# The low half of each W bank on GpSimd, and part of the one-hot scaling on VectorE

### Which function is being tuned?

```python
x = x + gnn(layernorm(x), edge_weight, bias, stack([src, dst]))
x = x + ffn(layernorm(x)[None], router_w, w1, b1, w2, b2)[0]

def gnn(x, nnz_weight, bias, edge_index):      # x: 1250 x 1024
    row, col = edge_index
    W = zeros((1024, 1024)).at[row, col].add(nnz_weight)
    return x @ W.T + bias

def ffn(x, ...):                               # 8 experts, top 2, hidden 512
    router_logits = einsum('bth,eh->bte', x, router_w)
    ...                                        # gelu(x w1 + b1) w2 + b2, mixed by softmax of the top 2
```

### Which lines change?

GpSimd does the subtraction of each bank's low half, behind and between its copies of the codes (`codeW`), four banks after them. The groups 12, 16, ... 40 are the ones where `on_vector` is true: for these VectorE scales three of the four chunks by the high part in one multiplication, from a table `whiD` that it writes once, and ScalarE, after a wait for that, scales the fourth.

```diff
+def on_vector(g):
+    return g >= FILLS and g % 4 == 0
...
+        whiD = sb("whiD", [P, NCHX, 2], F16)
...
             pool.wait_ge(S["wtab_done"], 1)
-            plain, _ = windows_plain(pool)
+            def take_low(b):
+
+                pool.wait_ge(S["whigh_done"], b + 1)
+                pool.tensor_tensor(stage[:, b % 4, :, 1, :], tsum[:, b % 2].rearrange("p (w n) -> p w n", n=P),
+                                   stage[:, b % 4, :, 0, :], ALU.subtract).then_inc(S["wlow_done"], 1)
+
+            plain, other = windows_plain(pool)
             with pool.If(plain):
                 for j in range(WINS // 8):
                     for k, first in enumerate(windows_of(pool, j)):
                         w = 8 * j + k
                         pool.tensor_copy(codeW[:, GRP * w:GRP * w + GRP, :], codeD[:, bass.ds(first, GRP), :]
                                          ).then_inc(S["codeW_done"], 1)
+                        if w % BANKW == BANKW - 1 and w // BANKW >= 4:
+                            take_low(w // BANKW - 4)
+                for b in range(BANKS - 4, BANKS):
+                    take_low(b)
...
-            def scale_group(g):
+            def scale_group(g, skip=0):
...
-                for k in range(GRP):
+                for k in range(skip, GRP):
                     ins = act.activation(hot4[:, k, :], hot4[:, k, :], ACT.Copy, scale=w4[:, k:k + 1])
                 ins.then_inc(S["hoth_done"], 1)
...
                     for g in range(scaled, groups_for(min(b + 1, BANKS - 1))):
-                        scale_group(g)
+                        if on_vector(g):
+                            act.wait_ge(S["hotv_done"], sum(map(on_vector, range(g + 1))))
+                        scale_group(g, GRP - 1 if on_vector(g) else 0)
...
             c_edge.inc(dve.tensor_copy(whi[:], whi16))
...
+            c_edge.inc(dve.tensor_copy(whiD[:], whi16.unsqueeze(2).to_broadcast(pair)))
...
+            def high_group(g):
+
+                c = GRP * g
+                dve.wait_ge(S["hotl_done"], g + 1)
+                three = hot[:, 0, c:c + GRP - 1, :].rearrange("p c (n t) -> p c n t", t=2)
+                by = whiD[:, c:c + GRP - 1, :].unsqueeze(2).to_broadcast([P, GRP - 1, P // 2, 2])
+                dve.tensor_tensor(three, three, by, ALU.mult).then_inc(S["hotv_done"], 1)
...
                 for b in range(BANKS):
-                    if b >= 3:
-                        take_low(b - 3)
                     if b >= 2:
                         take_sum(b - 2)
                     code_bank(b)
...
                         hot_group(g + 1)
                         low_group(g)
                         done = g + 1
+                        if on_vector(g):
+                            high_group(g)
-                take_low(BANKS - 3)
                 for b in (BANKS - 2, BANKS - 1):
                     take_sum(b)
-                    take_low(b)
```

More of the change, by code:

```diff
@@ L235, in build_program @@
         for name in """k32_in consts_in edges_in biases_in ffn_bias_in pads_set codes_set quant_done edges_turned
-                       wtab_done range_turned range_done range_row hot_done hotl_done hoth_done
+                       wtab_done range_turned range_done range_row hot_done hotl_done hoth_done hotv_done
                        code1h_done code1h_used bank_done codeW_done plow_done tsum_done whigh_done wlow_done dve_passed pool_passed act_passed sp_passed
@@ L477, in _ @@
                                          ).then_inc(S["codeW_done"], 1)
+                        if w % BANKW == BANKW - 1 and w // BANKW >= 4:
+                            take_low(w // BANKW - 4)
+                for b in range(BANKS - 4, BANKS):
+                    take_low(b)
+            with pool.If(other):
+                for b in range(BANKS):
+                    take_low(b)
             pool.wait_ge(S["lists_set"], 16)
@@ L901, in take_sum @@
                                   ALU.add).then_inc(S["tsum_done"], 1)
[L903 to L907, removed]
             def low1(t, h):
@@ L947, in _ @@
                         take_sum(b - 1)
-                        take_low(b - 1)
                 take_sum(BANKS - 1)
-                take_low(BANKS - 1)
             dve.wait_ge(S["biases_in"], 16)
```

### What did one profiled run look like?

How to read it: one execution, slowest core, us unless ns; L and a number is a source line. 1 busy time by engine, 2 the same in 40 slices (tenths; PEclk the granted TensorE clock), 3 DMA queues, 4 the chain that set the end, 5 groups by cost and what they waited for, 6 DMA issues and landing times.

```text
span 598.1 us, 11064 instructions
## 1 busy us (share of the span) xinstructions
PE 468.1 (78%) x2629; PEld 246.3 (41%) x2630; DVE 350.3 (59%) x676; ACT 248.3 (42%) x390; POOL 185.4 (31%) x407
## 2 busy tenths in 40 slices
PE   1157876769988889306899999999999999999830
PEld 0134543325544444203355455454454545555410
DVE  4959993338777766551565837657384673844400
ACT  0659991124333333201544636256272552722200
POOL 5573001244555555420122232124222332232120
PEclk9998997779999999756799999999999999999975
DMA  4202323777878885305575976949769597345566
GB/s 155 36 12 70 101 72 102 250 219 219 231 213 210 211 247 145 141 5 208 175 216 153 282 204 197 314 115 312 167 209 305 129 308 177 71 87 116 139 155 198
DMA packets 41182, 102.83 MB, mean 172 GB/s; under 512 B 8988, under 2 KB 17934, under 8 KB 40974
## 3 DMA queue, kind: packets, MB, share of 16 engines
q1 hardware_dynamic: 27694, 69.84, 36.5%
q0 software_dynamic: 9280, 31.50, 24.0%
q10 hardware_dynamic: 4176, 1.11, 0.9%
HBM read 75.12 MB, written 28.42 MB: 173 GB/s over the span
## 4 chain that ended last, share of the span: by engine, by line
PE 41%; DVE 16%; DMA 14%; issue 10%; POOL 8%; ACT 5%; SPq 2%; POOLq 1%; ACTq 0%; DVEq 0%
PE psW L1325 16%; PE psA L1348 15%; DMA arena<-rows,gidx 10%; PE psT L1168 4%; PE psW L1185 3%; DVE bn L718 2%; DMA xin<-x 2%; POOL nwt L434 2%; DVE xTs L883 2%; DVE xTs L911 2%; POOL nwt L433 1%; DMA acc<-xb,dest_i 1%; DVE arena L1025 1%; PE psW L1335 1%; ACT xTs L536 1%
## 5 line engine op out<-in xcount | busy, mean ns | idle before, releaser
L1325 PE MATMUL psW<-arena,xTs 128*128 (+1 forms) x576 | 132.7, 388 | 3.7 <-DVE xTs L1093 3.6
L1348 PE MATMUL psA<-arena,xTs 128*128 (+1 forms) x576 | 128.2, 379 | 1.7 <-DVE xTs L1120 1.7
L1325 PEld LDWEIGHTS psW<-arena,xTs 128*128 128x128 f16 x576 | 56.5, 100 | 69.9 <-issue 7.5
L1348 PEld LDWEIGHTS psA<-arena,xTs 128*128 128x128 f16 x576 | 56.2, 98 | 64.5 <-DVE xTs L1120 1.9
L1209 PE MATMUL psA<-arena,xTs 128*128 128x512 f16 x240 | 60.7, 405 | 11.7 <-DVE xTs L911 9.1
L513 POOL DMA_INDIRECT acc<-xb,dest_i x24 | 42.1, 1754 | 83.2 <-ACT xb L673 83.2
L1133 DVE SCALAR_TENSOR_TENSOR arena<-staging,arena 128x1024 f32 x56 | 65.4, 1219 | 1.7 <-issue 1.2
L673 ACT ACTIVATE xb<-xln,ents 128x1024 f32<-128x1024 f32 x24 | 27.5, 1145 | 86.6 <-DMA acc<-xb,dest_i 35.0
L682 ACT ACTIVATE arena<-staging 128x1024 f32 (+1 forms) x56 | 54.5, 1046 | 20.4 <-PE psA L1348 13.2
L1209 PE MATMUL psW<-arena,xTs 128*128 128x512 f16 x240 | 55.9, 386 | 7.9 <-DVE xTs L911 7.9
L1185 PE MATMUL psW<-arena,xTs 128*128 x256 | 38.4, 300 | 19.8 <-issue 17.8
(11 more groups left out here) (158 smaller groups left out, 589.4 us busy)
## 6 DMA issues: line engine op xcount, KB each, us to landing
staging<-w1u SPq DMA_DIRECT2D x32, 512.0 KB, 5.2
staging<-w2u SPq DMA_DIRECT2D x32, 512.0 KB, 5.9
xb<-bias SPq DMA_DIRECT2D x10, 512.0 KB, 6.0
xb<-x POOLq DMA_DIRECT2D x10, 512.0 KB, 5.8
acc<-arena SPq DMA_DIRECT2D x10, 512.0 KB, 3.7
rows<-staging SPq DMA_DIRECT2D x10, 512.0 KB, 5.6
out<-acc SPq DMA_DIRECT2D x9, 512.0 KB, 5.7
arena<-staging SPq DMA_DIRECT2D x64, 64.0 KB, 2.4
```

What stands on the lines that cost most here:

```text
L1325: ins = pe.matmul(psH, xsT[:, part, k, :], slot[:, wpart, k // 2, cols], start=(k == 0 and part == 0 and wpart == 0), stop=(k == KB - 1 an ...
L1348: ins = pe.matmul(psA[:, b, :], hT[:, part, f, :], slot[:, wpart, 4 + f, b * HALF:(b + 1) * HALF], start=(f == 0 and part == 0 and wpart = ...
```

### What were the times without the change?

| what | value |
|---|---|
| time, median of 3 runs | 600.21 us (598.29 to 600.37) |
| the profiled execution's own time | 599.96 us |
| span of its records | 598.1 us |
| mean granted TensorE clock | 0.925 of full speed |
| busy, share of the span | PE 78%, VectorE 59%, ScalarE 42%, GpSimd 31% |
| busy from 50 to 90 us (40 us) | VectorE 37.99, ScalarE 37.37, PE 30.46, GpSimd 0.00 us |

### What did the forecast say?

VectorE was taken to bound the middle of building W, ScalarE's scalings the chain after 82.86 us. Gains of 3.8 us less 0.7 made 3.1 us, so 600.2 becomes 597.1 us, range 593.0 to 601.3.

### Did it help?

The edit cost 1.2% of the run time.

The changed kernel takes 606.99 us (604.72 to 608.41, 4 runs) against 599.99 us for the kernel before: ratio 1.0119, 95% interval [1.0077, 1.0161]. It is slower by 7.0 us, and 597.1 us was predicted. The profiled execution took 605.81 us, its span 604.0 us.

A forecast was written before the change was run, and what follows sets the result against it.

The forecast's parts named there:

- What bounds the stage: Middle of building W, about 61 to 78 us: the chain of waits never leaves VectorE, 3.60 us per bank.
- The term that failed: VectorE's path while W is built: five subtractions less new multiplications gain 2.2 us, two early subtractions 1.0 us.
- The size of GpSimd's subtraction: Last bank's low half on GpSimd: 0.43 us for 512 elements, twice that plus 0.2 us fixed, 1.1 us.
- ScalarE's scalings on the path: Chain after 82.86 us, on ScalarE: about two of twelve scalings, 0.25 us each, go away, 0.6 us gained.
- eight multiplications and 24 scalings given up: While W is built: VectorE gets eight three-chunk multiplications, about 0.31 us each, 2.5 us in all; ScalarE loses 24 scalings.
- VectorE's copy of the new table: At the start, on VectorE: copying the table costs an estimated 0.3 us.
- The last bank: End of building W: VectorE's 0.70 us subtraction at 94.56 us becomes GpSimd's at 1.1 us, 0.4 us more.
- The way to a slower time: Banks of W: GpSimd's subtraction over 2.5 us makes ScalarE lose some 0.4 us per bank, about 603 us; slower 0.16.

### Why was the prediction wrong?

The prediction was 597.1 us, 3.1 us faster; the kernel became 7.0 us slower, 606.99 us. The main cause: GpSimd's subtraction is not done beside VectorE's work but in place of it. While it reads SBUF, a VectorE operation with two SBUF inputs stands still until it ends: 0.41 us became 1.37 us. With GpSimd busy as long, but only writing, the whole change took 595.97 us, ratio 0.9955 [0.9932, 0.9978]; with the subtraction its ratio is 1.0119 [1.0077, 1.0161]. About 9.8 us lie between the two. These two kernels differ in GpSimd's arithmetic, too. That the reading counts is seen from what is held: of VectorE's operations those with both inputs in SBUF, and of GpSimd's also its copies, which read and calculate nothing, but not the counter writes.

- What bounds the stage. VectorE was named as the engine that sets the pace in the middle of W, 3.60 us per bank. (That distance was read between two pieces of the chain of waits, and the piece at 68.61 us starts 0.08 us after its subtraction; from subtraction to subtraction, 68.53 to 72.21 us, it is 3.68.) This held, and it is why the standstills are paid in full: with one more GpSimd subtraction per bank that nobody waits for, the kernel before took 608.72 us in place of 598.97.
- The term that failed. "five subtractions between 61 and 78 us, 0.60 us each, less about 0.16 us per bank for the new multiplications, make 2.2 us", and 1.0 us for two earlier ones. These took VectorE's 0.60 us per bank for gone and GpSimd's time for free. In fact VectorE's standstills, for which the sum had no term, took by its means from 31 to 101 us (1413 for 1214 ns in 15 operations, 566 and 565 for 415 in 25 each, 522 for 358 in 6), 3.0 + 3.8 + 3.8 + 1.0 = 11.5 us. The 16 subtractions had given back 11.0 us, and six new multiplications took 2.1 us. So VectorE had 2.6 us more among the banks instead of less, and the last bank left PSUM 4.1 us later; the other 1.5 us were not traced.
- The size of GpSimd's subtraction. It was put at 1.1 us from a counter write of 8192 elements in 6954 ns; undisturbed ones take 1.15 us. The size was right, in part by luck: the doubling for two inputs was a guess, and a counter write of 512 elements took 0.56 us, not the 0.43 that went into it. What the subtraction does to its neighbour was missing.
- ScalarE's scalings on the path, 0.6 us gained. Two scalings of 0.25 us, on which the term stood, are 0.5 us. The prediction counted eight multiplications and 24 scalings given up; the trace has six and 18, since the last groups are not built. And without the GpSimd part, VectorE's multiplications alone made the kernel 2.7 us slower (601.7 us, ratio 1.0045 [1.0024, 1.0066]). They are a gain only once VectorE has room: where GpSimd merely writes, the kernel went from 1.0006 to 0.9955 of the time before when they were added.
- VectorE's copy of the new table, 0.3 us lost. It took 0.34 us.
- The last bank, 0.4 us lost. GpSimd's subtraction is longer by that much (1.15 against 0.69 us), but SyncE's next load went out 5.1 us late, 1.0 us more than the last bank. Putting the last two subtractions back on VectorE gained nothing (607.25 us): it did not shorten the stretch from the last bank's copy to that load, which took 9.25 us in place of 8.83, and 7.80 in the kernel before.
- The way to a slower time, 603 us. It feared that the two engines hinder each other, rightly, but by a subtraction of over 2.5 us for which ScalarE waits. The subtraction took 1.27 us in the mean, and the trace lists no wait of ScalarE for it. The 317 ns of GpSimd's copies, a mean, already held the same standstill from the other side. In the kernel before, a copy takes 0.19 us by itself, but 1.13 and 0.40 us beside VectorE operations of 1.22 and 0.41 us with both inputs in SBUF; beside VectorE's sum with an input in PSUM two copies take 0.31 us. VectorE's operations kept their length beside these short copies, so its half of the hindrance was not to be seen there. From the timeline before:

```profile
33.29 0.19 POOL L476 COPY codeW<-codeD 128x8 int16 x1 [0.56 <-issue]
...
42.38 1.22 DVE L883 TENSOR_TENSOR xTs<-staging,codeW 128x2048 f16<-128x2048 int16 x1
42.51 1.13 POOL L476 COPY codeW<-codeD 128x8 int16 x1
...
44.52 0.41 DVE L804 TENSOR_TENSOR arena<-arena,wloD 128x512 f16<-128x512 f16 x1
44.58 0.40 POOL L476 COPY codeW<-codeD 128x8 int16 x1
...
45.45 0.68 DVE L900 TENSOR_TENSOR xb<-psW,xb 128x512 f32<-128x512 f32 x1
45.52 0.31 POOL L476 COPY codeW<-codeD 128x8 int16 x2
```

The Trainium skill states this rule in "SBUF — State Buffer", section "Who interferes with whom": "A DVE instruction with two SBUF inputs contends with a GpSimd instruction that reads SBUF, not with one that only writes it". The traces agree: VectorE's operations on two SBUF inputs grew from 415 to 565 ns and from 1214 to 1413 ns in the mean beside the subtraction, and beside a GpSimd that only writes they had 419 and 1216 ns; its sum with one input in PSUM kept 682 ns. By the same page's section "Summary: rules for kernel authors" the second of two such operations to issue is blocked until the first finishes; the trace agrees, as a VectorE operation of 0.41 us ended 0.28 us behind the subtraction that it met.

Each part of the change was slower alone, too: GpSimd's subtractions without the new multiplications cost 4.0 us (602.97, ratio 1.0059 [1.0034, 1.0083]), the multiplications without GpSimd's subtractions 2.7 us, and both together 7.0 us. Of the first part's loss about 3.2 us are the reading, since the same kernel with GpSimd only writing has ratio 1.0006 [0.9982, 1.0031]. The kernel with the subtractions alone copies its last bank out of PSUM 0.5 us earlier than the kernel before, and still its time grows. Its profiled execution, the slowest of its eight, shows where but not why: the next stage's first load goes out 1.25 us later, and the expert stage takes 3.1 us longer.

### What carries over to other kernels?

Before moving work to GpSimd to relieve VectorE, look where the inputs of VectorE's other operations lie: if both are in SBUF and GpSimd reads SBUF too, the time is only moved, and it grows, because GpSimd is slower (1.15 us against 0.69 here). The trace shows it as single operations at two or three times their usual length, each ending about its own length behind GpSimd's; a mean over the group hides it. A dummy operation that nobody waits for tests whether another engine's work is free: here it cost 9.8 us.

### What did the runs show of the hardware beyond this?

Single long operations rather than a general slowing: the operation that meets the subtraction waits for its end (1.37 us in place of 0.41), and the next has its usual length (0.41). GpSimd waits in turn: subtractions that start while such a VectorE operation runs take up to 1.46 us in place of 1.15.

The expert stage, which the change does not touch, became longer too. From the first to the last of its 24 gated outputs it takes 272.7 us before and 274.4 after; in the four traces with the low halves' work on GpSimd it is 274.2 to 275.8 us. The kernel with the multiplications alone has 272.8 us, and the kernel before with the GpSimd subtraction that nobody waits for 273.2, so the subtraction as such is not what makes it longer. GpSimd's operations in the expert stage are slower: from the page after, where the page before has 1754 ns and 200 ns for these two.

```profile
L532 POOL DMA_INDIRECT acc<-xb,dest_i x24 | 43.5, 1811 | 81.0 <-ACT xb L694 81.0
...
L527 POOL COPY dest_i<-ents 128x1 int32 x24 | 6.0, 250 | 102.5 <-DMA acc<-xb,dest_i 102.5
```

The first of these two takes 1810 to 1817 ns in those four traces and 1754 or 1755 in the other three. What makes them slower was not tried. Of the 5.9 us between the two profiled spans, 598.1 and 604.0 us, 4.1 are lost among the banks, 1.0 from there to the next load and 1.7 in the expert stage, and 0.9 come back elsewhere. The stage is as long where GpSimd only writes (274.2 us), so it has no part in the 9.8 us that the reading costs.
